# Eight-row scan buffers, a first-layer inverse in two halves of rows, and an earlier request for scanned rows

**Trace summary.** One profiled execution on the slowest core, in us unless ns is written; L12 is line 12 of the kernel. 1 busy time (PEld: TensorE's weight loads), 2 busy tenths in 40 slices (PEclk: granted clock), 3 DMA queues, 4 the chain that ended last, 5 costly groups with the idle time before them and its releaser, 6 DMA issues. The chain is left out here.

```text
span 8834.4 us, 200078 instructions
## 1 busy us (share of the span) xinstructions
PE 7381.1 (84%) x77472; PEld 3603.2 (41%) x77472; DVE 6421.9 (73%) x9298; ACT 5487.7 (62%) x6317; POOL 621.2 (7%) x279
## 2 busy tenths in 40 slices
PE   6987987986996897898798798699987778777877
PEld 2243243244244225325324334333334555555555
DVE  7977977986996897797797797677776545555454
ACT  6944963972991892793595496277775444444444
POOL 0000000000000000000000000155553000000000
PEclk9988988998997998898898898899999889888989
DMA  7827846854954972982883684477776423344442
GB/s 221 212 88 236 218 115 203 221 137 171 228 138 152 242 179 84 270 209 71 257 215 102 220 220 115 151 255 252 247 251 225 153 107 110 121 163 163 157 141 105
DMA packets 751644, 1574.26 MB, mean 178 GB/s; under 512 B 59280, under 2 KB 322704, under 8 KB 715920
## 3 DMA queue, kind: packets, MB, share of 16 engines
q1 hardware_dynamic: 750736, 1561.70, 58.8%
HBM read 1024.60 MB, written 536.87 MB: 177 GB/s over the span
## 5 line engine op out<-in xcount | busy, mean ns | idle before, releaser
L547 ACT ACTIVATE arena<-arena,spline_knots 128x2048 f32<-128x2048 f32 x1536 | 2971.1, 1997 | 191.3 <-DVE arena L507 190.9
L564 PE MATMUL ps<-arena,spline_weights 128*32 128x512 f32 x24576 | 2744.5, 595 | 24.4 <-ACT arena L547 24.4
L507 DVE TENSOR_SCALAR arena<-arena,spline_knots 128x2048 f32<-128x2048 f32 x1536 | 2059.2, 1342 | 250.0 <-PE ps L564 181.7
L564 PEld LDWEIGHTS ps<-arena,spline_weights 128*32 128x32 f32 x24576 | 747.2, 110 | 1940.5 <-issue 1603.4
L1114 PE MATMUL ps<-images,w_taps 128*128 128x512 f32 x2048 | 965.2, 620 | 147.9 <-ACT images L1057 87.5
L920 PE MATMUL ps<-images,wc_scaled 128*128 128x512 f32 x2048 | 975.5, 618 | 38.9 <-ACT arena L936 30.2
L1086 DVE SCALAR_TENSOR_TENSOR images<-ps,small,images 64x512 f32<-64x512 f32 x1024 | 768.0, 750 | 299.6 <-PE ps L1114 277.3
L656 DVE BATCH_NORM_STATS2 stats<-images 128x6 f32<-128x512 f32 x1024 | 615.8, 679 | 192.0 <-DMA images<-scanned 189.3
L679 PE MATMUL ps<-ident,images 128*128 128x128 f32 x4096 | 538.4, 287 | 200.3 <-DMA images<-scanned 151.2
L753 ACT ACTIVATE arena<-ps 128x512 f32<-128x512 f32 x1024 | 535.7, 603 | 271.7 <-PE ps L679 271.0
L1037 ACT ACTIVATE images<-images,row_shift,row_scale 128x256 f32<-128x256 f32 x1024 | 529.6, 594 | 256.8 <-DMA images<-mid 253.9
(11 more groups left out here) (115 smaller groups left out, 6991.6 us busy)
## 6 DMA issues: line engine op xcount, KB each, us to landing
arena<-turned_x SPq DMA_DIRECT2D x2048, 256.0 KB, 4.8
arena<-in_x SPq DMA_DIRECT2D x512, 256.0 KB, 4.5
turned_x<-images SPq DMA_DIRECT2D x128, 1024.0 KB, 7.4
mid<-images SPq DMA_DIRECT2D x32, 4096.0 KB, 26.9
images<-mid SPq DMA_DIRECT2D x64, 2048.0 KB, 11.6
scanned<-images SPq DMA_DIRECT2D x64, 2048.0 KB, 15.4
images<-scanned SPq DMA_DIRECT2D x128, 1024.0 KB, 11.7
out<-arena SPq DMA_DIRECT2D x512, 256.0 KB, 3.3
```

Of the source, the lines that this page charges most:

```text
L507: eng.tensor_scalar(SQ[n % 4], U4[i % 3], ktab[:, at + d:at + d + 1], ktab[:, at + 3 + d:at + 4 + d], ALU.max, ALU.min).then_inc(clamped, 1)
L547: eng.activation(SQ[n % 4], SQ[n % 4], ACT.Square, bias=ktab[:, at + 8 + d:at + 9 + d]).then_inc(squared, 1)
L564: last = eng.matmul(PS[q * C:(q + 1) * C, i % 4 * 2 + part, :], diag[:, at:at + C], SQ[n % 4][:, q * SC:(q + 1) * SC], start=(d == 0 and p ...
```

**Timings so far.**

| what | value |
|---|---|
| the profiled execution's own time | 8836.19 us |
| its span, mean granted clock | 8834.4 us, 0.914 |
| busy PE, DVE, ACT, POOL | 84%, 73%, 62%, 7% |
| first and last row work of the scan (L1086, L1101's end) | 5691.0 us, 6749.2 us |
| ACT idle for `mid` loads (L1037) | 253.9 us, 55 times, longest 49.8 |
| DMA queue's loads waiting for stores (L1011), 5080 to 6480 us | 577.0 us, 46 times |
| landing of a `mid` spill, a `mid` load, a `scanned` store | 26.9, 11.6, 15.4 us |
| DMA share and GB/s, 6300 to 6400 us | 0.73, 249 |
| granted clock there | 0.95 |

**Computes.**

```python
x = x + _L0_conv_ref(_gn(x), L0_conv_grid, L0_conv_W)
x = x + _L1_conv_ref(_gn(x), L1_conv_R_real, L1_conv_R_imag, L1_conv_W, L1_conv_b)
x = x + _L2_conv_ref(_gn(x), L2_conv_w, L2_conv_b)      # the scan
x = x + _L3_conv_ref(_gn(x), L3_conv_kernel, L3_conv_conv_w, L3_conv_conv_b)
...
def step(carry, row):               # L2: row h needs row h-1
    x = row + carry
    r = jax.nn.relu(conv_row(x) + b)
    return (r, r)
...
v_out = jnp.moveaxis(u, -3, -1)     # L1: u is the inverse of the 32 x 32 low modes
w = x @ W.T + b
return jax.nn.relu(v_out + w)
```

**Patch.** The spills of each image's first half of rows are issued inside layer 1's inverse, which now does rows 0 to 127 of everything first and then rows 128 to 255; its pieces are 128 rows by four columns. The scan's four buffers hold eight rows, `scanned` is laid out in groups of eight rows, and the scan's working buffers move to the arena. The first 4 of the 16 fetches of a pair in layer 3 are issued at the end of the store of the pair before, or at the end of the scan.

```diff
-    scanned = nc.dram_tensor("scanned", [H // 4, P, B, 4 * J], F32, kind="Internal").ap()
+    scanned = nc.dram_tensor("scanned", [H // 8, P, B, 8 * J], F32, kind="Internal").ap()
...
-        def spill(eng, p):
+        def spill(eng, p, parts):
-            for part in range(4):
+            for part in parts:
                 e, half = part // 2, part % 2
                 eng.dma_start(mid[ds(p * 2 + e, 1), :, half * HW // 2:(half + 1) * HW // 2].squeeze(0),
                               X[:, part * HW // 2:(part + 1) * HW // 2]).then_inc(S(f"spilled_{part}"), 16)
...
                     if layer == 2:
-                        spill(eng, p)
+                        spill(eng, p, (1, 3))
...
+        def fetch_rows(eng, p, pieces):
+            for k in pieces:
+                for e in range(2):
+                    src = scanned[k * 4:(k + 1) * 4, :, ds(p * 2 + e, 1), :].rearrange("c p b n -> p c (b n)")
+                    dst = X[:, e * HW + k * 4 * CH:e * HW + (k + 1) * 4 * CH]
+                    eng.dma_start(dst.rearrange("p (c n) -> p c n", c=4), src)\
+                       .then_inc(S(f"fetched_{e * 8 + k}"), 16)
...
                     if layer == 3:
...
+                        fetch_rows(eng, p, range(2, 8))
...
+            PARTS = 2 if layer == 1 else 1
+            JB, HB = 2 * PARTS, H // PARTS
+            def place(n):
+                part, r = divmod(n, NB // PARTS)
+                return slice(part * HB, (part + 1) * HB), r % 2, r // 2 * JB
...
+                    if layer == 1:
+                        eng.wait_ge(added, use * NB + NB // 2)
+                        spill(eng, p, (0, 2))
...
-                            for k in range(2):
+                            for k in range(JB):
                                 for m in (n, n + 1):
-                                    e, j = m % 2, m // 2 * 2 + k
-                                    last = eng.matmul(bank(m)[:, :, k], QB[e * 64:(e + 1) * 64, j * P:(j + 1) * P],
-                                                      gh[e * 64:(e + 1) * 64, :], start=False, stop=(k == 1))
+                                    rows, e, j = place(m)
+                                    last = eng.matmul(bank(m)[:, :, k],
+                                                      QB[e * 64:(e + 1) * 64, (j + k) * P:(j + k + 1) * P],
+                                                      gh[e * 64:(e + 1) * 64, rows], start=False, stop=(k == JB - 1))
...
+        ROWS_IN = [X[:, k * 2 * B * RC:(k + 1) * 2 * B * RC].rearrange("p (b n) -> p b n", b=B) for k in range(4)]
+        ROWS_Z = [ARENA[:, k * B * RC:(k + 1) * B * RC].rearrange("p (b n) -> p b n", b=B) for k in range(2)]
...
-                        eng.dma_start(ROWS_IN[s], mid_rows[:, :, ds(c * RC, RC)]).then_inc(fetched[s], 16)
+                        eng.dma_start(ROWS_IN[s], mid_rows[:, :, ds(c * 2 * RC, 2 * RC)]).then_inc(fetched[s], 16)
...
-                        eng.wait_ge(row_added, (c + 1) * RR + 4)
+                        eng.wait_ge(row_added, (c + 1) * 2 * RR + 4)
                         eng.dma_start(scanned[ds(c, 1)].squeeze(0), ROWS_IN[s]).then_inc(stored[s], 16)
...
+                    fetch_rows(eng, 0, range(2))
...
+                    if ahead is not None:
+                        eng.wait_ge(turned, (p + 1) * NST)
+                        fetch_rows(eng, ahead, range(2))
                     for u in range(LS):
                         eng.wait_ge(sent[u], ((p + 1) * (NST // LS) + 1) * 16)
```

More of the change, by code:

```diff
@@ L873, in inverse @@
             GB = 4
+            PARTS = 2 if layer == 1 else 1
[3 more added lines that the diff above has]
+                return slice(part * HB, (part + 1) * HB), r % 2, r // 2 * JB
             def columns(n):
-                e, jj = n % 2, n // 2 * 2
-                return X[:, e * HW:(e + 1) * HW].rearrange("p (h j) -> p h j", j=J)[:, :, jj:jj + 2]
+                rows, e, j = place(n)
+                return X[:, e * HW:(e + 1) * HW].rearrange("p (h j) -> p h j", j=J)[:, rows, j:j + JB]
             def bank(n):
-                return PS[:, n % 8, :].rearrange("p (h j) -> p h j", j=2)
+                return PS[:, n % 8, :].rearrange("p (h j) -> p h j", j=JB)
             def copy_wave(k, g):
@@ L887, in inverse, with _ @@
             with nc.Block() as block:
-                if ahead is not None:
-                    @block.sync
-                    def _(eng):
+                @block.sync
+                def _(eng):
+                    if ahead is not None:
                         eng.wait_ge(wave, (use + 1) * NWS)
                         fetch_ahead(eng, ahead)
+                    if layer == 1:
+                        eng.wait_ge(added, use * NB + NB // 2)
+                        spill(eng, p, (0, 2))
                 @block.tensor
@@ L981, in build_program @@
         JP = J + 1
-        ROWS_IN = [X[:, k * B * RC:(k + 1) * B * RC].rearrange("p (b n) -> p b n", b=B) for k in range(4)]
-        ROWS_Z = [X[:, (4 + k) * B * RC:(5 + k) * B * RC].rearrange("p (b n) -> p b n", b=B) for k in range(2)]
-        ROWS_V = [X[:, 6 * B * RC + k * B * JP:6 * B * RC + (k + 1) * B * JP].rearrange("p (b n) -> p b n", b=B)
+        NRP = NRC // 2
+        ROWS_IN = [X[:, k * 2 * B * RC:(k + 1) * 2 * B * RC].rearrange("p (b n) -> p b n", b=B) for k in range(4)]
+        ROWS_Z = [ARENA[:, k * B * RC:(k + 1) * B * RC].rearrange("p (b n) -> p b n", b=B) for k in range(2)]
+        AT_V, AT_R = 2 * B * RC, 2 * B * RC + 2 * B * JP
+        ROWS_V = [ARENA[:, AT_V + k * B * JP:AT_V + (k + 1) * B * JP].rearrange("p (b n) -> p b n", b=B)
                   for k in range(2)]
-        ROWS_R = [X[:, 6 * B * RC + 2 * B * JP + k * B * J:6 * B * RC + 2 * B * JP + (k + 1) * B * J]
-                  for k in range(4)]
+        ROWS_R = [ARENA[:, AT_R + k * B * J:AT_R + (k + 1) * B * J] for k in range(4)]
         def scan():
@@ L1001, in scan, with rows_in @@
             mid_rows = mid.rearrange("b p n -> p b n")
+            def rows_in(s):
+                return ROWS_IN[s // 2][:, :, s % 2 * RC:(s % 2 + 1) * RC]
             def product(g, r, parts=slice(0, P)):
@@ L1017, in _ @@
                         load(s, s, 0)
-                    with eng.Fori(0, NRC // 4 - 1) as t:
+                    with eng.Fori(0, NRP // 4 - 1) as t:
                         for s in range(4):
@@ L1023, in _ @@
                         if s == 0:
-                            load(NRC - 1, 3, NRC // 4 - 1)
-                        store(NRC - 4 + s, s)
+                            load(NRP - 1, 3, NRP // 4 - 1)
+                        store(NRP - 4 + s, s)
                     for s in range(4):
-                        eng.wait_ge(stored[s], (NRC // 4 + 1) * 16)
+                        eng.wait_ge(stored[s], (NRP // 4 + 1) * 16)
+                    fetch_rows(eng, 0, range(2))
                 @block.scalar
@@ L1033, in normalise @@
                         if part == 0:
-                            eng.wait_ge(fetched[s], (t + 1) * 16)
+                            if s % 2 == 0:
+                                eng.wait_ge(fetched[s // 2], (t + 1) * 16)
                             eng.wait_ge(rows[G - 1], c * RR + 4)
                         for b in range(part * 4, part * 4 + 4):
-                            last = eng.activation(ROWS_Z[s % 2][:, b, :], ROWS_IN[s][:, b, :], ACT.Identity,
+                            last = eng.activation(ROWS_Z[s % 2][:, b, :], rows_in(s)[:, b, :], ACT.Identity,
                                                   bias=row_shift[:, b:b + 1], scale=row_scale[:, b:b + 1])
@@ L1040, in normalise, with eight @@
                             last.then_inc(zr, 1)
-                    def four(t, end):
-                        for s in range(4):
+                    def eight(t, end):
+                        for s in range(8):
                             for r in range(RR):
-                                h = (t * 4 + s) * RR + r
+                                h = (t * 8 + s) * RR + r
                                 ahead = s + (1 if r < RR - 1 else 2)
-                                if not (end and ahead > 3):
-                                    normalise(t * 4 + ahead, ahead % 4, t + ahead // 4, (r + 1) % RR)
+                                if not (end and ahead > 7):
+                                    normalise(t * 8 + ahead, ahead % 8, t + ahead // 8, (r + 1) % RR)
                                 eng.wait_ge(row_added, h + 1)
                                 for g in range(G):
-                                    if end and s == 3 and r == RR - 1:
+                                    if end and s == 7 and r == RR - 1:
                                         eng.wait_ge(conv[g], h + 2)
@@ L1061, in _ @@
                     normalise(1, 1, 0, 0)
-                    with eng.Fori(0, NRC // 4 - 1) as t:
-                        four(t, False)
-                    four(NRC // 4 - 1, True)
```

(26 more changed lines are left out.)

**Predicted.** Three places were taken as bound by transfers that start late: the first layers' pair ends, the scan and layer 3's first fetches. Savings 125 + 20 + 70 + 50 - 25 = 240 us, to 8580 us, between 8490 and 8680.

**After the run.** The edit saved 3.2% of the run time.

The changed kernel took 8537.45 us (median of 4 runs, 8524.02 to 8545.8) beside 8820.31 us for the kernel before: ratio 0.9675, 95% interval 0.9655 to 0.9694. That is 283 us less. The profiled execution's span went from 8834.4 to 8536.3 us, 298.1 us less.

A forecast was written before the change was run, and what follows sets the result against it.

The forecast's parts named there:

- Spills that start during the inverse: End of the first seven pairs: TensorE's 18.41 us wait for the next images nearly vanishes, about 125 us saved.
- The drain before the scan: Last pair of the first layers: with half the bytes gone during the inverse, its drain shortens by about 20 us.
- a longer first load and last store: Scan's start and end: the eight-row transfers give back 18 us, leaving 70 us of the scan's 90.
- Doubling the inverse's instructions: Layer 1's inverse: 16 instructions become 32 of half the columns, weight loads double; 0.2 us per 128 groups, 25 us lost.
- The feared 0.125 us for each instruction: Rival, layer 1's inverse: weight loads set the pace, 256 us lost; scan gains nothing; about 8880 us; no chance of its own.
- The scan's waits: Scan: 4.13 us a row against 3.67 without load waits; all waits gone worth 118 us, 90 counted.
- I took off 28 us: Scan: only 90 of 118 us counted, because the DMA rate asked rises from 249 to about 285 GB/s.
- the round trip of a buffer: Scan: store 15.4 us, then load 11.6 us, sets the pace, against a four-row period of 16.5 us.
- The longer runs in DRAM: Scan: with eight rows, transfers whose runs double to 2 KB need not double in time; no separate size given.
- The early fetch: Layer 3's pair starts: first fetch starts about 5 us earlier, second piece there too; about 7 us seven times, 50 us.

The follow-up runs named there:

- loads six ahead: Changed kernel with eight scan buffers of four rows instead of four of eight, each load issued six chunks ahead; 8552.71 us, ratio 0.9737.

**Why the prediction was right, and which of its steps were not.**

The measured 8537.45 us lies within 8490 to 8680 and 43 us under the forecast 8580. The main cause is that the engines no longer wait for transfers in two places: at the start of each pair of the first layers, where TensorE's waits for new images fell from 159.4 to 35.5 us over seven handovers, and in the scan, whose rows now come every 3.66 us with no wait but for the first load. Of the 298.1 us that the profiled span lost, 139.9 us lie in the first layers up to the scan's first row and 112.6 us in the scan; 48.8 us lie in the periods of layer 3. (A period is the time from the memset of one pair's forward transform to that of the next.)

1. *Spills that start during the inverse save 7 x 18, about 125 us.* Right: the seven periods shrank by 126.2 us, the small cost of the inverse's halves already in them, with TensorE's wait for the next pair's images down from 18.41 to 3.01 us at the first handover and from 159.4 to 35.5 us over all seven. With the spills alone put back behind the inverse, the waits were 19.06 and 169.3 us, each period 16.7 us longer, and the kernel took 8678.82 us.

2. *The drain before the scan is 20 us shorter, and a longer first load and last store give back 18.* About right. The scan's first row came 13.7 us earlier than before, measured from the last memset, and 22.4 us later when the spills alone were put back. The share of the larger first load can be read off the kernel with four buffers of four rows: there the same stretch was 205.1 us against 211.9 with eight rows, 7 us. At the other end only 0.8 us was lost up to layer 3's first memset.

3. *Doubling the inverse's instructions costs 0.2 us a group, 25 us.* Too large. The group's 32 instructions took 2.06 us against 2.00 for 16, and the group as a whole 5.61 against 5.56 us: about 6 us over 128 groups. The feared 0.125 us for each instruction did not appear: with half the columns one took 0.064 us, and the doubled weight loads stayed hidden.

4. *The scan's waits are worth 118 us, of which 90 are won.* The direction was right, the size too low and the mechanism only half right. The scan lost 112.6 us, every wait but the first load's: I took off 28 us for a DMA rate that would have to rise from 249 to about 285 GB/s, and it rose to 285 to 289, at a DMA share of 0.79. What held the scan was not the depth of the buffers, as "the round trip of a buffer" has it, but a chain in the one queue that issues: each load waited for the store issued just before it, and the next store went out behind that load. One load and one store every 16 to 18 us makes 4.13 us a row over the whole scan, against 3.66 that the engines need. Four buffers of four rows, with the rest of the change kept, took 1050.5 us of scan. Doubling the buffers' number in place of their size (the same bytes) left the chain: 1001.0 us of scan, quick only while the stock lasted. Letting each load wait for the store before the last one removed the chain with four-row transfers of 1 KB runs: 944.7 us of scan, against 945.5 with eight-row buffers. The eight rows work because the serial store and load, 11.1 + 16.7 us, fit into the 29.3 us of eight rows, while with four rows 15.4 us of a store beside a load and the issue filled the 14.6 us of four rows and more.
   The Trainium skill, in "DMA: Bandwidth & Descriptors", section "Anatomy of one DMA — SWDGE (gpsimd) path", says that DMA engines do not wait on semaphores and that any wait happens on the issuing sequencer before dispatch. By that rule a wait holds back all that the queue would issue behind it, and the trace of the kernel before agrees for SyncE's queue: it stood at a load for 759.6 us of the scan, until a store had landed, and the next store went out about 1 us behind that load.

5. *The longer runs in DRAM help the transfers of the scan.* Not so. With the eight-row loads cut into two of 1 KB runs, the scan took 944.5 us and the kernel 8536.04 us.

6. *The early fetch saves 7 us a pair in layer 3.* The number was hit, 7.0 us, by luck; the reason was wrong. With the early request alone taken back the periods grew by 1.3 us, from 253.1 to 254.4, not to the 260.1 of before. The step left out what else stands between TensorE and its first work: the branch back to the head of the loop over pairs. Behind it TensorE went on after 6.1 to 7.7 us with the early fetches, and after 3.7 to 4.1 us with them taken back; the packets with the engines' code began to move 3.6 to 4.8 us behind the branch, against 0.9 to 1.0. So the wait for the fetch, 15 to 17 us, turned into about as long a wait for the block's end and for code.
   The other 5.7 us came with runs of 2 KB in place of 1 KB in layer 3's fetches. With the early request the periods were 252.3, 253.1 and 253.2 us with 2 KB runs in three kernels and 256.1, 256.7 and 257.8 us with 1 KB runs in three others. The difference lies at the end of the store: issuing the four early fetches took the queue 7.1 to 7.6 us with 1 KB runs and 2.8 to 3.0 us with 2 KB, and from TensorE's last work to the branch 14.1 to 14.4 us passed against 9.9 to 10.4 (means of the three kernels each). Without the early request the longer runs show elsewhere: TensorE's forward transform, from its first spectral product on, during which rows still land, was 3.2 us shorter than before. The layout of `scanned` and the runs changed together and were not told apart.

The errors did not cancel; they all made the forecast saving too small: 22 us too little in the scan, about 20 us too much for the inverse, 10 us too much given back at the scan's start and end. Together that is 52 of the 58 us by which the profiled span shrank more than the 240 us of the forecast. The luck is in layer 3, where a wrong reason gave the right number.

**What to carry to other kernels.**

When a queue issues loads and stores of a ring in turn, look at which store each load waits for, not only at the number of buffers: a load that goes one buffer short of the ring waits for the store just issued, and its wait holds the next store too. Test it by giving up one buffer of look-ahead; a deeper ring with the same wait only adds a stock that runs out, so compare an early with a late stretch of the loop. Before crediting a prefetch, ask what the engine will meet when the data is there, and what else has to come the same way: in layer 3 it was the end of the block and then the engine's own code behind a branch, which the prefetched bytes delayed.

**What was not expected of the hardware.**

A 2 MB store that was issued 1 us behind a 2 MB load landed in 15.4 us; one that was issued 0.6 us ahead of the load, in the kernel with loads six ahead, landed in 7.5 us and the load in 14.2. A 4 MB store alone took 11.1 us. The DMA engines showed a busy share of 0.71 to 0.76 in the scan of the kernel before and moved 245 to 255 GB/s, and 0.78 to 0.80 at 281 to 289 GB/s with eight-row buffers, so a share of 0.75 was neither a limit nor a sign of spare time that anything used. With loads six ahead and two transfers in flight together the share was 0.86 for the same 288 GB/s. That is not the price of 1 KB runs: the eight-row loads cut into runs of 1 KB had a share of 0.78 to 0.79 at 285 to 288 GB/s. Whether the smaller transfers or their overlap make it was not tested.

Fetches that are already in the queue delay code. In the 36 passes round layer 3's loop with early fetches (six kernels), the first code packet never moved sooner than 3.6 us behind the branch; in the 13 without them (two kernels) it always did within 1.1 us.
